# A fused transformer block on one core: DRAM layouts by partition, a last unit in another order, a tail in halves

## The chip, the cores and the metric

The kernel runs on one core of a Trainium2 chip. The number is the time of one execution on the device in microseconds (us), median over runs. A core has TensorE (PE) for matrix products, with weight loads shown as PEld, VectorE (DVE), ScalarE (ACT) and GpSimd (POOL) for everything elementwise, and SyncE (SP), which issues the DMAs here. Each works through its own queue of instructions in order; semaphores tie them together.

## The reference

The block is a feed-forward layer, attention, and the same feed-forward layer again, each on normalised tokens and added to x. The tokens are 2 x 1024 rows of 256 floats.

```python
x = x + 0.5 * ffn(layernorm(x), W1, W2, W3)
x = x + attn(layernorm(x), Wqkv, bqkv, Wo, bo)
x = x + 0.5 * ffn(layernorm(x), W1, W2, W3)

def ffn(x, W1, W2, W3):            # hidden size 1024
    hidden = silu(x @ W1.T) * (x @ W3.T)
    return fwht(hidden) @ W2.T     # Walsh-Hadamard transform over the hidden axis

def attn(x, Wqkv, bqkv, Wo, bo):   # 16 heads of 16
    k, q, v = split((x @ Wqkv + bqkv))
    scores = k q^T / 4 ;  scores = triu(scores) - 10000 * tril(ones, k=-1)
    return (softmax(scores, axis=2) applied to v) @ Wo + bo
```

## The kernel before

The 2048 tokens are cut into 4 chunks of 512 (`CH`, `NC`), a chunk into 4 tiles of 128 (`TPC`). All weights and all tokens are loaded at the start and stay on the chip. The Hadamard transform is folded into W2 once. To keep float32 accuracy a product is made of three passes (`PASSES`) over values split into a high part (rounded, made by ScalarE as a rule) and a low part (the rest, made by VectorE): `xt` for the transposed normalised tokens, `w1`, `w3`, `w2`, and `uh`, `ul` for the hidden values.

The order is written out by hand for each engine. **Head** (lines 344 to 361 on SyncE, 588 to 613 on TensorE): SyncE issues the loads one after another on one queue: chunk 0 of x, the identity, a quarter of w1 and of w3, w2, a second quarter of both, the rest, then the other chunks, wqkv, wo and small constants. TensorE multiplies zeros meanwhile (`multiply_zeros`, line 551), then transposes chunk 0 and goes on with the first products. Weight parts are split as they come in (`w13_part`, lines 887 and 1172), and VectorE does the first three stages of the transform on w2 (lines 1160 and 1165) between them.

**Feed-forward** (`feed_forward`, line 529): for each of 8 blocks `hc` of 128 hidden values `up` makes the gate and the linear product (six matmuls each, line 508), ScalarE applies silu (893), VectorE multiplies (1178), ScalarE and VectorE make `uh` (899) and `ul` (1183), and one block later `down` (523) adds twelve matmuls into `ps_down`. When a chunk is through, VectorE adds it to x (1149) and SyncE stores it (454).

**Attention**: 8 units (2 batches, 4 groups of 4 heads) with 12 steps each. In a step, `scores` (720) makes the scores of 4 heads in two pairs of banks, ScalarE takes exponentials (1035), GpSimd masks the diagonal tiles (1516), and `values` (735) multiplies with v one step later. The last unit (`body` with `last`, line 800) runs 9 slots t; between them stand the attention's end for chunk 0 and the start of the second feed-forward: transposes of attention output (`AT_SLOT`), output projection (`WO_SLOT`), transposes of normalised tokens (`norm_transposes`, `OUT_SLOT`, line 467), and behind the slots `up(NC * NH, 0, 0)`, the last `values`, and the transposes of `o_raw` (708). `att_transposes(1)` (467, from `o_now`) is the first thing that the following feed-forward does (line 854). up(0) and up(1), down(0) in the text are those of the second feed-forward's chunk 0.

Of the kernel before, what the change touches and what calls it, by code (L numbers as in the profile page):

```python
# [25 lines left out]
F32 = mybir.dt.float32  # L26
# [37 lines left out]
ZEROS_BEFORE, ZEROS_AFTER = 20, 8  # L64

# [82 lines left out]
def macaron(nc, x_d, w1t_d, w3t_d, w2t_d, wqkv_d, wo_d, bqk_d, bv_d, bo_d, had_d, ident_d, tri_d,  # L148
            after_d, count_d, floor_d, out_d):
    ctx = ExitStack()  # L150
    with ctx:
# [3 lines left out]
        def sem(name):  # L155
            return ctx.enter_context(nc.semaphore(name))
# [9 lines left out]
        def take_turns(*groups):  # L166

            made = []
            for g in groups[1:]:
# [11 lines left out]
            [("wqkv_raw", [P, ND, 3 * D], F32), ("wo_raw", [P, ND, D], F32), ("w1_raw", [P, ND, HIDDEN], F32),  # L181
             ("w2_raw", [P, NH, D], F32), ("w3_raw", [P, ND, HIDDEN], F32)],
# [94 lines left out]
        out_sent = sem("out_sent")  # L277

# [15 lines left out]
        WSPLIT = 4  # L294
# [6 lines left out]
        AT_SLOT, WO_SLOT, OUT_SLOT = 0, 2, 6  # L301
# [41 lines left out]
        def _(sp):  # L343
            x_t = x_d.rearrange("(t p) n -> p t n", p=P)
            sp.dma_start(x[:, 0:TPC, :], x_t[:, 0:TPC, :]).then_inc(ld_x[0], 16)
            sp.dma_start(ident[:], ident_d).then_inc(ld_ident, 16)
            for i, cols in enumerate((slice(0, WP), slice(WP, 2 * WP), slice(2 * WP, HIDDEN))):
# [6 lines left out]
            sp.dma_start(chunk_of(x, 1), chunk_of(x_t, 1)).then_inc(ld_x[1], 16)  # L354
            for c in range(2, NC):
                sp.dma_start(chunk_of(x, c), chunk_of(x_t, c)).then_inc(ld_x[c], 16)
            sp.dma_start(wqkv_raw[:], wqkv_d.rearrange("(c p) n -> p c n", p=P)).then_inc(ld_wqkv, 16)
            sp.dma_start(wo_raw[:], wo_d.rearrange("(c p) n -> p c n", p=P)).then_inc(ld_wo, 16)
# [93 lines left out]
            for c in range(NC):  # L452
                sp.wait_ge(res_added, RES["FF2"] + c + 1)
                sp.dma_start(chunk_of(out_d.rearrange("(t p) n -> p t n", p=P), c), chunk_of(x, c)
                             ).then_inc(out_sent, 16)
            sp.wait_ge(out_sent, 16 * NC)
# [3 lines left out]
        def _(pe):  # L460
# [39 lines left out]
            def up(k, c, hc):  # L500

                for ps, w, freed, done in ((ps_gate, w1, silu_done, gate_done), (ps_lin, w3, u_done, lin_done)):
# [41 lines left out]
            def last_down(layer, c):  # L544
                down((layer * NC + c) * NH + NH - 1, NH - 1, 0)

# [253 lines left out]
            def body(unit, par, visit, last):  # L800
# [5 lines left out]
                for t in range(NSTEP if not last else NSTEP - AHEAD):  # L806
# [24 lines left out]
                if last:  # L831

                    pe.wait_ge(xt_lo, fill_no("OUT", 0) + 1)
                    pe.wait_ge(xt_hi, fill_no("OUT", 0) + 1)
                    pe.wait_ge(ring_free, ring0 + pos)
# [29 lines left out]
            last_down(1, NC - 1)  # L865
# [3 lines left out]
        def _(act):  # L869
# [12 lines left out]
            def w13_part(n):  # L882
# [4 lines left out]
                nc.scalar.copy(w[:, 0, :, cols], raw[:, :, cols]).then_inc(w13_hi, 1)  # L887
# [24 lines left out]
            def feed_forward(layer, c, extra):  # L912
                for hc in range(NH):
# [170 lines left out]
            feed_forward(1, NC - 1, lambda hc: None)  # L1084
# [3 lines left out]
        def _(dve):  # L1088
# [78 lines left out]
            def w13_part(n):  # L1167
# [4 lines left out]
                nc.vector.tensor_tensor(w[:, 1, :, cols], raw[:, :, cols], w[:, 0, :, cols].bitcast(F32),  # L1172
# [73 lines left out]
            def feed_forward(layer, c, extra):  # L1246
                for hc in range(NH):
# [193 lines left out]
            feed_forward(1, NC - 1, following(NC - 2, None))  # L1441
            add_residual("FF2", NC - 1)
# [211 lines left out]
```

## Time and profile before

| | |
|---|---|
| median of 3 runs | 616.9 us (615.53 to 616.95) |
| the profiled execution | 616.94 us, span 615.2 us |
| PE busy | 593.1 us, 96% |
| DVE busy | 408.9 us, 66% |
| ACT busy | 287.8 us, 47% |
| POOL busy | 144.2 us, 23% |
| HBM read, written | 19.48 MB, 8.39 MB |
| packets | 26482, of which 23632 under 2 KB |

The span is the part of the execution in which the engines work; all starts in the rows count from its beginning. A busy time says how much an engine works, not whether something waits for it. That is in the chain of work that ended last, which goes from the last instruction back to what released it, and so on. TensorE's granted clock is full through the run (0.996 in the mean).

### The profile page before, as it was taken

Reading aid. Unit: us, or ns where it says so; the run is one execution under the profiler, and the core shown is the slowest. Engines: PE = TensorE matmul, PEld = TensorE weight load, DVE = VectorE, ACT = ScalarE, POOL = GpSimd, SP = SyncE. Lnnn points to the kernel's source line nnn. Section 1 sums busy time; section 2 is a strip of 40 time slices with the busy share of each in tenths; the row PEclk is TensorE's granted clock in tenths of the full one; section 3 lists DMA queues with packets and bytes.
Section 4 is the critical chain, followed back from the end, with each engine's and each line's share of the span. In section 5 each row is a group of like instructions: output and inputs, shape, how many; then the busy total and the mean of one; then the engine's idle time right before and its main releaser. Section 6 shows DMA issues by size and latency. Waiting matters only on the chain.

```text
span 615.2 us, 11638 instructions
## 1 busy us (share of the span) xinstructions
PE 593.1 (96%) x3890; PEld 402.1 (65%) x3890; DVE 408.9 (66%) x795; ACT 287.8 (47%) x440; POOL 144.2 (23%) x229
## 2 busy tenths in 40 slices
PE   8999999999989889999999999999999999999996
PEld 4778888888867534444343434444537889898885
DVE  6775665663679568888888888888643644546433
ACT  4433333323452656666666666565564332323231
POOL 1054100000355642414141424242420100100000
PEclk9999999999999989999999999999999999999999
DMA  8400000000277232212021202020000010010101
GB/s 292 157 2 1 1 0 0 1 1 1 57 209 196 54 94 62 79 29 79 26 78 26 78 26 78 26 53 1 3 0 1 2 33 2 2 34 0 35 0 35
DMA packets 26482, 28.53 MB, mean 46 GB/s; under 512 B 4176, under 2 KB 23632, under 8 KB 26448
## 3 DMA queue, kind: packets, MB, share of 16 engines
q1 hardware_dynamic: 26448, 28.08, 15.9%
q8 instruction: 21, 0.34, 0.2%
q14 instruction: 13, 0.11, 0.1%
HBM read 19.48 MB, written 8.39 MB: 45 GB/s over the span
## 4 chain that ended last, share of the span: by engine, by line
PE 84%; DVE 6%; ACT 3%; issue 2%; POOL 2%; DMA 1%; SPq 1%; DVEq 0%; POOLq 0%; ACTq 0%
PE bank L508 28%; PE pair L523 15%; PE bank L735 11%; PE pair L720 10%; PE bank L693 9%; ACT probs L1035 2%; PE bank L699 2%; PE pair L467 2%; DVE mp L1323 2%; PE pair L648 2%; PE pair L495 1%; PE bank L708 1%; POOL stage L1489 1%; PE bank L676 1%; PE bank L679 1%
## 5 line engine op out<-in xcount | busy, mean ns | idle before, releaser
L1323 DVE TENSOR_REDUCE mp<-bank 128x1 f32<-128x512 f32 (+3 forms) x304 | 183.9, 656 | 32.7 <-PE bank L699 20.2
L508 PE MATMUL bank<-xt,w 128*128 128x512 f32 (+1 forms) x768 | 187.9, 394 | 1.0 <-DVE w L1172 0.7
L1035 ACT ACTIVATE probs<-pair 128x1024 f32<-128x1024 f32 (+1 forms) x192 | 146.1, 811 | 75.3 <-PE pair L720 75.1
L508 PEld LDWEIGHTS bank<-xt,w 128*128 128x128 f32 x768 | 140.3, 189 | 29.3 <-DVE w L1172 1.1
L523 PE MATMUL pair<-w,uh 128*128 128x256 f32 x512 | 102.4, 284 | 1.6 <-DVE ul L1183 1.6
L693 PE MATMUL bank<-ks,qs 96*128 96x512 bf16 (+3 forms) x384 | 98.7, 328 | 0.8 <-DVE mp L1323 0.5
L899 ACT CAST uh<-u 128x512 fp32r<-128x512 f32 x64 | 39.7, 620 | 110.3 <-DVE u L1178 100.1
L1178 DVE TENSOR_TENSOR u<-u,bank 128x512 f32<-128x512 f32 x64 | 43.8, 684 | 70.0 <-PE bank L508 69.2
L720 PE MATMUL pair<-qs,ks 99*128 99x512 bf16 (+3 forms) x384 | 87.7, 329 | 2.2 <-ACT probs L1035 1.2
L523 PEld LDWEIGHTS pair<-w,uh 128*128 128x128 f32 x512 | 83.9, 191 | 4.5 <-DVE ul L1183 2.0
L735 PE MATMUL bank<-probs,vg 128*32 128x512 f32 (+3 forms) x768 | 83.0, 504 | 1.5 <-ACT probs L1035 1.4
L1183 DVE TENSOR_TENSOR ul<-u,uh 128x512 fp32r<-128x512 f32 x64 | 44.9, 701 | 45.6 <-ACT uh L899 45.6
L523 PE MATMUL pair<-w,ul 128*128 128x256 f32 x256 | 72.5, 283 | 0.0
L1516 POOL TENSOR_SCALAR_AFFINE_SELECT probs<-probs 128x512 f32<-128x512 f32 x64 | 40.6, 635 | 131.6 <-ACT probs L1035 131.5
L893 ACT ACTIVATE u<-bank 128x512 f32<-128x512 f32 x64 | 38.3, 598 | 70.8 <-PE bank L508 70.8
L693 PEld LDWEIGHTS bank<-ks,qs 96*128 96x128 bf16 x384 | 32.8, 97 | 58.0 <-DVE mp L1323 32.5
L720 PEld LDWEIGHTS pair<-qs,ks 99*128 99x128 bf16 x384 | 29.9, 98 | 40.3 <-ACT probs L1035 21.6
L523 PEld LDWEIGHTS pair<-w,ul 128*128 128x128 f32 x256 | 49.0, 191 | 2.5 <-issue 0.2
L1455 POOL TENSOR_SCALAR ve<-mv 128x4 f32<-128x4 f32 x12 | 2.7, 228 | 203.5 <-DVE mv L1099 203.5
L699 PE MATMUL bank<-tri_b,ident_b 128*128 128x128 bf16 x256 | 43.3, 220 | 0.0
L735 PEld LDWEIGHTS bank<-probs,vg 128*32 128x32 f32 x768 | 15.3, 108 | 28.3 <-issue 18.7
L1489 POOL TENSOR_TENSOR stage<-r,stage 128x512 bf16<-128x512 f32 x16 | 18.5, 1161 | 43.8 <-ACT stage L983 43.8
(126 smaller groups left out, 503.5 us busy)
## 6 DMA issues: line engine op xcount, KB each, us to landing
parts<-stage SPq DMA_DIRECT2D x32, 192.0 KB, 2.8
qs<-parts SPq DMA_DIRECT2D x16, 192.0 KB, 2.9
qs<-parts SPq DMA_DIRECT2D x48, 64.0 KB, 2.6
ks<-parts SPq DMA_DIRECT2D x16, 192.0 KB, 3.0
ks<-parts SPq DMA_DIRECT2D x48, 64.0 KB, 2.6
x<-in_x SPq DMA_DIRECT2D x4, 512.0 KB, 9.2
out_tokens<-x SPq DMA_DIRECT2D x4, 512.0 KB, 3.0
w_raw<-in_w2t SPq DMA_DIRECT2D x1, 1024.0 KB, 7.8
```

Source lines behind the costliest of these rows:

```text
L508: last = nc.tensor.matmul(ps[hc % 2][:], w[:, wp, d, hc * P:(hc + 1) * P], xt[:, bass.ds(c, 1), xp, d, :].rearrange("p o t -> p (o t)"), s ...
L523: last = nc.tensor.matmul(ps_down[:, t // 2, (t % 2) * D:(t % 2 + 1) * D], lhs[:, hc % 2, t * P:(t + 1) * P], w2[:, wp, hc, :], start=hc = ...
L693: last = nc.tensor.matmul(out[:, k * n:(k + 1) * n], qs[0:SROWS, par, a // TPC, h + k, (a % TPC) * P:(a % TPC + 1) * P], ks[0:SROWS, par, ...
L699: last = nc.tensor.matmul(out[:, (k + 1) * n - P:(k + 1) * n], ident_b[:], tri_b[:], start=False, stop=True, skip_group_check=True)
L720: last = nc.tensor.matmul(ps_s[p][:, hh, 0:CH - q0], ks[:, par, j // TPC, h, (j % TPC) * P:(j % TPC + 1) * P], qs[:, par, c, h, q0:CH], st ...
L735: last = nc.tensor.matmul(ps_o[VW * h:VW * (h + 1), q0:CH], vg[:, par, j, h, :], probs[:, s % RING, h, 0:CH - q0], start=j == 0, stop=j * ...
L899: nc.scalar.copy(uh[:, hc % 2, :], u[:, hc % 2, :]).then_inc(uh_done, 1)
L1035: nc.scalar.activation(probs[:, s % RING, 2 * p:2 * p + 2, 0:CH - q0], ps_s[p][:, :, 0:CH - q0], ACT.Exp, scale=SCALE).then_inc(p_done, 1)
L1178: nc.vector.tensor_tensor(u[:, hc % 2, :], u[:, hc % 2, :], ps_lin[hc % 2][:], ALU.mult).then_inc(u_done, 1)
L1183: nc.vector.tensor_tensor(ul[:, hc % 2, :], u[:, hc % 2, :], uh[:, hc % 2, :].bitcast(F32), ALU.subtract).then_inc(ul_done, 1)
L1323: nc.vector.reduce_max(mp[:, at:at + heads], src[:, 0:heads * n].rearrange("p (h n) -> p h n", n=n), AX.X).then_inc(ring_free, 1)
L1516: nc.gpsimd.affine_select(out=tile, in_=tile, compare_op=ALU.is_ge, fill=0.0, base=0, pattern=[[0, GH], [1, P]], channel_multiplier=-1).th ...
```

## The change

Three edits. The arrays in DRAM are laid out so that each partition's part of a transfer is one piece: x and the output as (chunk, partition, tile, column), w2, wqkv and wo by partition, w1 and w3 by partition and quarter. On the chip w1_raw and w3_raw get the same order. In the last unit the normalised chunk's transposes go from slot 6 to slot 5, the gate half of up(0) into slot 7, and `att_transposes(1)` from the feed-forward into the unit, ahead of the last transposes of o_raw. In the last block of the last chunk u, uh, ul are made in halves of 256 columns; the down product, the addition and the store each go by two of four tiles.

```diff
-            x_t = x_d.rearrange("(t p) n -> p t n", p=P)
-            sp.dma_start(x[:, 0:TPC, :], x_t[:, 0:TPC, :]).then_inc(ld_x[0], 16)
+            sp.dma_start(chunk_of(x, 0), x_d[0]).then_inc(ld_x[0], 16)
...
-                    sp.dma_start(raw[:, :, cols], w_d.rearrange("(c p) n -> p c n", p=P)[:, :, cols]).then_inc(loaded[i], 16)
+                    sp.dma_start(raw[:, quarters], w_d[:, quarters]).then_inc(loaded[i], 16)
...
-                    sp.dma_start(w2_raw[:], w2t_d.rearrange("(c p) n -> p c n", p=P)).then_inc(ld_w2, 16)
+                    sp.dma_start(w2_raw[:], w2t_d).then_inc(ld_w2, 16)
...
-        AT_SLOT, WO_SLOT, OUT_SLOT = 0, 2, 6
+        AT_SLOT, WO_SLOT, OUT_SLOT, UP_SLOT = 0, 2, 5, 7
...
+            for half in range(2):
+                tiles = slice(2 * half, 2 * half + 2)
+                sp.wait_ge(last_added, half + 1)
+                sp.dma_start(out_d[NC - 1, :, tiles], chunk_of(x, NC - 1)[:, tiles, :]).then_inc(out_sent, 16)
...
+            def final_down():
+
+                hc = NH - 1
+                for half in range(2):
+                    pe.wait_ge(last_ul, half + 1)
+                    for t in (2 * half, 2 * half + 1):
+                        for n, (wp, up_) in enumerate(PASSES):
+                            lhs = (uh, ul)[up_]
+                            last = nc.tensor.matmul(ps_down[:, half, (t % 2) * D:(t % 2 + 1) * D],
+                                                    lhs[:, hc % 2, t * P:(t + 1) * P], w2[:, wp, hc, :],
+                                                    start=False, stop=n == 2, skip_group_check=True)
+                    last.then_inc(last_down_done, 1)
...
                         else:
+                            if last and t == UP_SLOT:
+                                pe.wait_ge(xt_lo, fill_no("OUT", 0) + 1)
+                                pe.wait_ge(xt_hi, fill_no("OUT", 0) + 1)
+                                pe.wait_ge(ring_free, ring0 + pos)
+                                up(NC * NH, 0, 0, (0,))
...
-                    up(NC * NH, 0, 0)
+                    up(NC * NH, 0, 0, (1,))
                     values(UNITS * NSTEP - 1, NSTEP - 1, par, unit)
+                    pe.wait_ge(p_done, 2 * NSTEP * UNITS)
+                    att_transposes(1)
                     ring_item(("ot", 1, 0, 0), 1, ring0 + pos, unit, par, unit)
...
-                    if hc == 0:
+                    if hc == 0 and not (isinstance(c, int) and c == 1):
                         att_transposes(c)
...
+            for half in range(2):
+                cols = slice(half * CH // 2, (half + 1) * CH // 2)
+                act.wait_ge(last_u, half + 1)
+                nc.scalar.copy(uh[:, (NH - 1) % 2, cols], u[:, (NH - 1) % 2, cols]).then_inc(last_uh, 1)
...
+            for cols in halves:
+                nc.vector.tensor_tensor(u[:, b, cols], u[:, b, cols], ps_lin[b][:, cols], ALU.mult).then_inc(last_u, 1)
+            for half, cols in enumerate(halves):
+                dve.wait_ge(last_uh, half + 1)
+                nc.vector.tensor_tensor(ul[:, b, cols], u[:, b, cols], uh[:, b, cols].bitcast(F32), ALU.subtract
+                                        ).then_inc(last_ul, 1)
+            for half in range(2):
+                dve.wait_ge(last_down_done, half + 1)
+                xc = chunk_of(x, NC - 1)[:, 2 * half:2 * half + 2, :]
+                nc.vector.tensor_tensor(xc, xc, ps_down[:, half, :].rearrange("p (a n) -> p a n", a=2), ALU.add
+                                        ).then_inc(last_added, 1)
...
-        "x": np.ascontiguousarray(np.asarray(L0_attn_x).reshape(TOKENS, D)),
+        "x": np.ascontiguousarray(np.asarray(L0_attn_x).reshape(NC, TPC, P, D).transpose(0, 2, 1, 3)),
```

How this moves TensorE's instructions at the end of the last unit, from the scores of slot 7 on (qs,ks are scores, probs,vg values, xt,w the up product, o_raw and o_now the two kinds of transposes). Before:

```order
1138 L720 MATMUL pair<-qs,ks 128x256 [waits p_done]
...
1142 L735 MATMUL bank<-probs,vg 32x384 [waits p_masked,p_done]
...
1148 L735 MATMUL bank<-probs,vg 32x256 [waits p_masked,p_done]
1149 L735 MATMUL bank<-probs,vg 32x256 x3
1150 L508 MATMUL bank<-xt,w 128x512 [waits ring_free,silu_done,xt_hi,xt_lo]
1151 L508 MATMUL bank<-xt,w 128x512 x5
1152 L508 MATMUL bank<-xt,w 128x512 [waits u_done]
1153 L508 MATMUL bank<-xt,w 128x512 x5
1154 L735 MATMUL bank<-probs,vg 32x128 [waits p_masked,p_done]
1156 L708 MATMUL bank<-ident,o_raw 128x128 [waits o_copied,ring_free]
1158 L467 MATMUL pair<-ident,o_now 128x128 [waits xt_hi,o_taken,xt_lo,o_copied,p_done,ring_free]
1160 L508 MATMUL bank<-xt,w 128x512 [waits silu_done]
```

And in the changed kernel:

```order
1138 L737 MATMUL pair<-qs,ks 128x256 [waits p_done]
...
1142 L512 MATMUL bank<-xt,w 128x512 [waits ring_free,silu_done,xt_hi,xt_lo]
1143 L512 MATMUL bank<-xt,w 128x512 x5
1144 L752 MATMUL bank<-probs,vg 32x384 [waits p_masked,p_done]
...
1150 L752 MATMUL bank<-probs,vg 32x256 [waits p_masked,p_done]
1151 L752 MATMUL bank<-probs,vg 32x256 x3
1152 L512 MATMUL bank<-xt,w 128x512 [waits u_done]
1153 L512 MATMUL bank<-xt,w 128x512 x5
1154 L752 MATMUL bank<-probs,vg 32x128 [waits p_masked,p_done]
1156 L470 MATMUL pair<-ident,o_now 128x128 [waits xt_hi,xt_lo,o_taken,p_done]
1158 L725 MATMUL bank<-ident,o_raw 128x128 [waits o_copied,ring_free]
1160 L512 MATMUL bank<-xt,w 128x512 [waits xt_lo,xt_hi,o_copied,silu_done,p_done,ring_free]
```

The first six up matmuls have moved ahead of the values 32x384, and the o_now transposes ahead of those of o_raw.

The earlier place, slot 5 of the same unit on TensorE (xn is the normalised chunk). Before:

```order
1124 L720 MATMUL pair<-qs,ks 128x512 [waits p_done]
1126 L720 MATMUL pair<-qs,ks 128x512 [waits p_done]
1128 L735 MATMUL bank<-probs,vg 32x512 [waits p_done]
1130 L467 MATMUL bank<-ident,xn 128x128 [waits xn_done]
1132 L720 MATMUL pair<-qs,ks 128x384 [waits p_done]
```

And in the changed kernel:

```order
1124 L470 MATMUL bank<-ident,xn 128x128 [waits xn_done]
1126 L737 MATMUL pair<-qs,ks 128x512 [waits p_done]
1128 L737 MATMUL pair<-qs,ks 128x512 [waits p_done]
1130 L752 MATMUL bank<-probs,vg 32x512 [waits p_done]
1132 L737 MATMUL pair<-qs,ks 128x384 [waits p_done]
```

The xn transposes have moved ahead of one slot's scores and values.

VectorE's end of the program, before:

```order
546 L1178 TENSOR_TENSOR u<-u,bank 128x512 [waits lin_done,silu_done]
547 L1183 TENSOR_TENSOR ul<-u,uh 128x512 [waits uh_done]
548 L1149 TENSOR_TENSOR x<-x,pair 128x512 [waits down_done]
549 L1149 TENSOR_TENSOR x<-x,pair 128x512
550 L151 UNCONDITIONAL_BRANCH
```

And in the changed kernel:

```order
546 L1474 TENSOR_TENSOR u<-u,bank 128x256 [waits lin_done,silu_done]
547 L1474 TENSOR_TENSOR u<-u,bank 128x256
548 L1477 TENSOR_TENSOR ul<-u,uh 128x256 [waits last_uh] x2
549 L1482 TENSOR_TENSOR x<-x,pair 128x512 [waits last_down_done] x2
550 L152 UNCONDITIONAL_BRANCH
```

u and ul are two instructions of half the width each, and each addition waits for its own half of the product.

## Rows read from the trace of the kernel before

**Rows 1.** Shares of the chain that ended last, by engine (page, part 4).

```profile
PE 84%; DVE 6%; ACT 3%; issue 2%; POOL 2%; DMA 1%; SPq 1%; DVEq 0%; POOLq 0%; ACTq 0%
```

**Rows 2.** Chain in order of time, head: start us, us, what.

```profile
0.81 3.56 DMA x<-in_x
...
16.86 1.22 DVE w L1172 x2
...
18.12 3.02 PE bank L508 x12
```

**Rows 3.** Chain in order of time, tail.

```profile
606.75 0.70 DVE u L1178
...
607.47 0.63 ACT uh L899
...
608.12 0.70 DVE ul L1183
...
608.87 1.70 PE pair L523 x12
```

**Rows 4.** Windows: share of DMA and GB/s are the last two columns; engines' busy us ahead.

```profile
15.00:16.00 1.00, 1.00 (x6) 0.84 (x5) 1.00 (x2) 0.00 (x0) 0.00 (x0) 1.00 1.10 346
...
18.00:19.00 1.00, 0.88 (x4) 0.74 (x5) 1.00 (x3) 0.01 (x1) 0.00 (x0) 1.00 1.05 391
```

**Rows 5.** Timeline, head: start us, us, engine, line, operation, out<-in, count, idle before.

```profile
1.26 6.90 PE L551 MATMUL bank<-stage 128*128 128x512 bf16 x20 [1.26 <-DVE stage L1192]
...
2.83 0.47 SPq L351 DMA_DIRECT2D w_raw<-in_w2t  x1
...
9.70 0.59 ACT L930 CAST xt<-pair 128x512 fp32r<-128x512 f32 x1 [1.35 <-PE pair L562]
...
11.52 1.22 DVE L1160 TENSOR_TENSOR v_all<-w_raw 128x1024 f32<-128x1024 f32 x1
```

**Rows 6.** Timeline, last unit of the attention and what follows, all engines.

```profile
449.54 1.68 DVE L1109 TENSOR_SCALAR xn<-x,mv,rstd 128x256 f32<-128x256 f32 x4 [0.93 <-POOL rstd L1457]
...
451.92 1.94 ACT L1035 ACTIVATE probs<-pair 128x1024 f32<-128x1024 f32 x2 [0.27 <-PE pair L720]
...
453.93 0.63 POOL L1516 TENSOR_SCALAR_AFFINE_SELECT probs<-probs 128x512 f32<-128x512 f32 x1 [3.83 <-ACT probs L1035]
...
454.92 1.06 PE L735 MATMUL bank<-probs,vg 128*32 128x512 f32 x8
...
457.06 0.85 PE L735 MATMUL bank<-probs,vg 128*32 128x384 f32 x8 [0.40 <-ACT probs L1035]
...
461.80 0.42 PE L735 MATMUL bank<-probs,vg 128*32 128x128 f32 x8
...
463.02 0.63 PE L708 MATMUL bank<-ident,o_raw 128*128 128x128 f32 x4 [0.80 <-ACT o_raw L1045]
...
464.25 1.09 PE L467 MATMUL pair<-ident,o_now 128*128 128x128 f32 x8 [0.61 <-DVE num L1348]
...
466.47 0.69 DVE L1183 TENSOR_TENSOR ul<-u,uh 128x512 fp32r<-128x512 f32 x1 [0.69 <-ACT uh L899]
...
467.94 0.28 PE L523 MATMUL pair<-w,uh 128*128 128x256 f32 x1
```

**Rows 7.** DMA issues (page, part 6): KB each, median us from issue to landing.

```profile
qs<-parts SPq DMA_DIRECT2D x48, 64.0 KB, 2.6
...
out_tokens<-x SPq DMA_DIRECT2D x4, 512.0 KB, 3.0
w_raw<-in_w2t SPq DMA_DIRECT2D x1, 1024.0 KB, 7.8
```

**Rows 8.** Timeline, tail: the two additions.

```profile
610.60 1.28 DVE L1149 TENSOR_TENSOR x<-x,pair 128x512 f32<-128x512 f32 x2 [1.78 <-PE pair L523]
```

**Rows 9.** Groups by line and form, whole run: busy us, mean ns | idle.

```profile
L1348 DVE TENSOR_TENSOR num<-bank,em 128x256 f32<-128x256 f32 x16 | 6.7, 418 | 0.0
...
L962 ACT CAST sides<-sides_f 128x256 fp32r<-128x256 f32 x1 | 0.4, 403 | 0.0
```

More of the change, by code:

```diff
@@ L64 @@
 ZEROS_BEFORE, ZEROS_AFTER = 20, 8
+WSPLIT = 4
 STEPS = [(c, j, max(0, j * P - c * CH)) for c in range(2) for j in range(KT) if j * P < (c + 1) * CH]
@@ L293, in macaron @@
         RES = {"FF": 0, "FF2": NC}
-        WSPLIT = 4
         WP = HIDDEN // WSPLIT
@@ L498, in output_projection, with up @@
                 last.then_inc(wo_done, 1)
-            def up(k, c, hc):
-                for ps, w, freed, done in ((ps_gate, w1, silu_done, gate_done), (ps_lin, w3, u_done, lin_done)):
+            def up(k, c, hc, sides_of=(0, 1)):
+                both = ((ps_gate, w1, silu_done, gate_done), (ps_lin, w3, u_done, lin_done))
+                for ps, w, freed, done in [both[side] for side in sides_of]:
                     if not isinstance(k, int) or k >= 2:
@@ L886, in w13_part @@
                 cols = slice((n // 2) * WP, (n // 2 + 1) * WP)
-                nc.scalar.copy(w[:, 0, :, cols], raw[:, :, cols]).then_inc(w13_hi, 1)
+                nc.scalar.copy(w[:, 0, :, cols], raw[:, n // 2]).then_inc(w13_hi, 1)
             def gate(k, hc):
@@ L910, in downs_before, with feed_forward @@
                     eng.wait_ge(down_done, c + (RES["FF"], RES["FF2"])[layer])
-            def feed_forward(layer, c, extra):
-                for hc in range(NH):
+            def feed_forward(layer, c, extra, blocks=NH):
+                for hc in range(blocks):
                     k = (layer * NC + c) * NH + hc
@@ L1083, in _ @@
                 feed_forward(1, c, following(c + 1))
-            feed_forward(1, NC - 1, lambda hc: None)
+            feed_forward(1, NC - 1, lambda hc: None, NH - 1)
+            gate(2 * NC * NH - 1, NH - 1)
+            downs_before(act, 1, NC - 1, NH - 1)
+            for half in range(2):
+                cols = slice(half * CH // 2, (half + 1) * CH // 2)
+                act.wait_ge(last_u, half + 1)
+                nc.scalar.copy(uh[:, (NH - 1) % 2, cols], u[:, (NH - 1) % 2, cols]).then_inc(last_uh, 1)
         @block.vector
@@ L1244, in _, with feed_forward @@
                 dve.wait_ge(ld_x[c], 16)
-            def feed_forward(layer, c, extra):
-                for hc in range(NH):
+            def feed_forward(layer, c, extra, blocks=NH):
+                for hc in range(blocks):
                     k = (layer * NC + c) * NH + hc
@@ L1440, in _ @@
                 feed_forward(1, c, following(c - 1, c + 1))
-            feed_forward(1, NC - 1, following(NC - 2, None))
-            add_residual("FF2", NC - 1)
+            feed_forward(1, NC - 1, following(NC - 2, None), NH - 1)
+            halves = [slice(half * CH // 2, (half + 1) * CH // 2) for half in range(2)]
+            b = (NH - 1) % 2
+            dve.wait_ge(silu_done, 2 * NC * NH)
+            dve.wait_ge(lin_done, 2 * NC * NH)
+            for cols in halves:
[9 more added lines that the diff above has]
+                                        ).then_inc(last_added, 1)
         @block.gpsimd
@@ L1635, with by_partition, by_quarter @@
     bqkv = np.asarray(L0_attn_bqkv)
+    def by_partition(w):
+        return np.ascontiguousarray(w.reshape(-1, P, w.shape[1]).transpose(1, 0, 2))
+    def by_quarter(w):
+        return np.ascontiguousarray(by_partition(w).reshape(P, ND, WSPLIT, -1).transpose(0, 2, 1, 3))
     arrays = {
-        "x": np.ascontiguousarray(np.asarray(L0_attn_x).reshape(TOKENS, D)),
-        "w1t": np.ascontiguousarray(np.asarray(L0_ffn_W1).T),
-        "w3t": np.ascontiguousarray(np.asarray(L0_ffn_W3).T),
-        "w2t": np.ascontiguousarray(np.asarray(L0_ffn_W2).T),
-        "wqkv": np.ascontiguousarray(np.asarray(L0_attn_Wqkv)),
-        "wo": np.ascontiguousarray(np.asarray(L0_attn_Wo)),
+        "x": np.ascontiguousarray(np.asarray(L0_attn_x).reshape(NC, TPC, P, D).transpose(0, 2, 1, 3)),
+        "w1t": by_quarter(np.asarray(L0_ffn_W1).T),
+        "w3t": by_quarter(np.asarray(L0_ffn_W3).T),
+        "w2t": by_partition(np.asarray(L0_ffn_W2).T),
+        "wqkv": by_partition(np.asarray(L0_attn_Wqkv)),
+        "wo": by_partition(np.asarray(L0_attn_Wo)),
         "bqk": np.ascontiguousarray(bqkv[:2 * D].reshape(4, P).T),
```

35 lines of the change are left out of this document (16 added, 19 removed).

## The prediction

> **What bounds the kernel now.** I read the chain that ended last first, since it alone says which engine a saved microsecond must come from. TensorE holds 84% of it, VectorE 6%, ScalarE 3%, DMA 1% [rows 1]. So an edit pays only in three places: before TensorE's work becomes continuous, where TensorE pauses, and behind its last matmul. The chain in order of time shows the first. The load of the first chunk of tokens holds the chain from 0.81 us for 3.56 us, then it runs through VectorE and GpSimd, and at 16.86 VectorE still splits weights (1.22 us for two) before TensorE goes on at 18.12 [rows 2]. From there the chain is TensorE to the attention. Second comes the last attention unit (449 to 468 us), third the tail from 606.75 us on, where each engine waits for the one before [rows 3].
>
> **The change, part 1: loads as one piece per partition.** Pieces of tokens and w2 were 1 KB (256 floats), of wqkv 3 KB; now all are 2 to 8 KB. What is this worth? Loads are issued in order on one queue, so by counting bytes the slice 15 to 16 us moves tokens in 1 KB pieces (346 GB/s) and 18 to 19 wqkv in 3 KB pieces (391) [rows 4]. That is 13% more. The first chunk is 524 KB, 1.5 us at 346 and 1.34 at 391: 0.17 us. A quarter as many pieces may also shorten the start of that transfer, which these rows don't separate; for it I add 0.13. I take 0.3 us, bounds 0 (the 3.56 us hold 2.1 of fixed time beside 1.5 of data, and only the fixed part may count) and 0.75 (the data part halved).
> The gain is passed on only up to a cap. TensorE first multiplies 20 blocks of zeros, 1.26 + 6.90 = 8.16 us, whatever the loads do, and 8 transposes (1.09 us to the last result, as at 464.25 [rows 6]) must follow before ScalarE's copy, now at 9.70 [rows 5]. It can come at 9.2 at best, so at most 0.5 us of an earlier load goes on. Is anything else late next on VectorE? It needs w2 at 11.52 [rows 5]; w2 lands at 2.83 + 7.8 = 10.63 [rows 5, 7]. That cover is 0.9 us and does not shrink if loads are faster. The other loads are hidden: VectorE's queue, with w1's and w3's second quarter at 16.86 [rows 2], decides when TensorE goes on at 18.12. **Head: -0.3 us.**
> The rate deserves a second look, since the row 15:16 holds 346 GB/s for 1 KB pieces. The page "DMA: Bandwidth & Descriptors" of the Trainium skill (Specifications) puts line rate at pieces of 512 B and up, and the HBM side's limit for a core at about 358 GB/s. By that, 1 KB pieces are already at the limit and the head gains nothing; the row at 391 GB/s speaks against the limit of 358.
>
> **Part 2: the last unit.** TensorE's order changes in three places: the transposes of the normalised chunk go one slot forward (before the scores of slot 5), the six gate matmuls go into slot 7, and the transposes of chunk 1's attention go ahead of those of o_raw.
> - Are the transposes ready a slot earlier? xn is done at 449.54 + 1.68 = 451.22, and the scores of slot 5, whose first results ScalarE takes at 451.92, begin right then [rows 6]. So no wait, but these scores come 0.85 us later, as long as the eight transposes hold the engine (464.25 to 465.10). ScalarE then ends its two exponentials at 454.7 instead of 453.86; GpSimd's mask (0.63, now from 453.93) ends at 455.46, and the values of that step start at 455.5 instead of 454.92: 0.6 late [rows 6]. The scores between were held back by the transposes before and aren't any more.
> - With the gate in slot 7, TensorE does scores (455.91 + 0.6 = 456.5, 0.43), then six matmuls (twelve take 3.02 us to the last result [rows 2], 2.75 without the 0.27 that the result takes: 1.38 for six) and is at 458.3. The pause of 0.40 ahead of the values at 457.06 is gone [rows 6]. From those values to the end of the twelve matmuls it was 457.06 to 461.80, 4.74 us; without six of them 3.36, less some 0.2 in which it waited for exponentials that are now done. So the last values start at 461.5 instead of 461.8. GpSimd and ScalarE have their results for them before 461. **-0.3.**
> - Behind the last values: ScalarE copies o_raw (0.6), TensorE sat until 463.02, did four transposes, then waited for VectorE, did eight transposes from 464.25 (1.09 to the result, 0.85 of its time) and began up(1) at 465.10 [rows 6]. Now the eight stand in the first of these waits, so up(1) starts 0.85 us sooner behind the values; it ends at about 466.6 and down(0) would follow. But down(0) needs ul, and the chain copy, transposes, VectorE, GpSimd, VectorE (u), ScalarE (uh), VectorE (ul) is unchanged: ul was done at 466.47 + 0.69 = 467.16, and with the last values 0.3 earlier at 466.86, so down(0) starts at 466.9 instead of 467.94 [rows 6]. Of the 1.04, 0.3 came with the values. **-0.7.** After it TensorE is continuous, so this stays.
> Both ends for part 2: if the late results of slot 5 come back as a pause behind the gate as well, the last values start 0.4 late instead of 0.3 early, and 0.3 is left; if the 0.6 by which those values are late is hidden, 1.6. I take 1.0, by the rows.
>
> **Part 3: the tail in halves.** Now: product 606.75, uh 607.47, ul 608.12, twelve matmuls 608.87 (1.70 us to the last result) [rows 3], then two additions of 1.28 together, 610.60 to 611.88, then the store [rows 8]. A half of the VectorE work is 128x256 elements, 0.417 us by the row of that form, with a second one 0.33 behind; ScalarE's 128x256 copy to the same type takes 0.403, and I take 0.41 (0.62 whole) [rows 3, 9].
> - u: 606.75 to 607.17, second half 607.50. uh: 607.20 to 607.61, second 607.94. ul: 607.64 to 608.07, second 608.40.
> - Matmuls start at 608.12. Twelve take 1.43 one after another, so six take 0.72, and 0.27 pass to the result: halves are done at 609.11 and 609.83 (the second ul is early enough).
> - Additions: 609.14 to 609.83, and 609.86 to 610.55. The last store is issued 1.33 us earlier. If halves cost as much as wholes, only 0.6 is left; that is the lower bound.
> - The last store is 256 KB. The store of 512 KB took 3.0 us to landing [rows 7], of which 524 KB at 346 GB/s are 1.5; half of that goes, 0.75. The first half, issued 0.7 us ahead, is through by then. Lower bound: a load of 64 KB takes 2.6 [rows 7], so perhaps only 0.3 goes; upper bound 0.9.
> **Tail: -1.33 - 0.75 = -2.1**, from -0.9 to -2.4. The stores of the chunks before are far from the end and hidden by TensorE's work.
> On the store's fixed part: the Trainium skill's page "DMA: Bandwidth & Descriptors" (Anatomy of one DMA) gives 2.0 us plus bytes at 436 GB/s, by which halving saves 0.6 and the sum would be 0.15 us less. This store's own landing of 3.0 us is near that formula's 3.2.
>
> **The sum.** The profiled execution took 616.94 us, 615.2 of them the span; the 1.7 around it don't change. 616.94 - 0.3 - 1.0 - 2.1 = 613.5. That execution lies at the median of the runs (616.9), so the forecast stands for the median too.
>
> **Rivals.**
> - A. Larger pieces give nothing: the load of 3.56 us is made of fixed time, and the store's landing also keeps its fixed part (0.3 instead of 0.75 less). For it: a 64 KB load takes 2.6, a 192 KB one little more. Against it: 346 against 391 GB/s [rows 4]. 616.94 - 1.0 - 1.33 - 0.3 = 614.3. The page's 512 B rule leads to the same zero in the head.
> - B. The last unit gives nothing or less: the late exponentials of slot 5 pass through masks and values and eat what filling the pauses brings. For it: ScalarE's results are what TensorE waits for here. Against it: the eight transposes fill a wait of 0.8 us in any case. 616.94 - 0.3 - 2.1 - 0.2 = 614.3. With A as well 615.1.
> - C. Slower: pieces of 4 and 8 KB, each wholly for one partition, load one engine's path at a time and the rate in the head falls. Place: the first 2.16 MB (x0, ident, w1, w3, w2), which now take from about 2.0 to 10.63 us, 250 GB/s. Beyond 11.52 VectorE waits for w2. The gains behind are 3.1 us and the cover is 0.9, so the kernel is slower from about 12.7 us for these bytes, under 170 GB/s. At half of today's rate w2 lands at 19.3, 7.8 late: 616.94 + 7.8 - 3.1 = 621.6. Against it: the row with 3 KB pieces is the fastest of the head.
> - D. The change doesn't do what it says: halves cost nearly what wholes do and wait for each other at each handover. 0.6 instead of 1.33 in the tail: 614.3. Against it: the 128x256 row.
>
> **How the numbers follow.** Forecast 0.60, A 0.15, B 0.11, D 0.08, A with B 0.03, C 0.03. The bounds of the forecast's own terms give 616.94 - 0.5 - 1.6 - 2.4 = 612.4 at one end, and the runs before lie up to 1.4 us apart, so 612.2. At the other end A, B and D all lie at 614.3, and with half of that spread and A with B beside them I go to 615.3. 0.3% is 1.85 us, about what a measurement of this kernel tells from no change: faster means under 615.05. The forecast, A, B and D lie below, A with B beside it. Faster 0.86, within 0.3% 0.11, slower 0.03.
>
> **What would show it.** In the changed kernel's trace: the first statistics on VectorE at 4.1 instead of right behind 0.81 + 3.56 = 4.37 and TensorE's continuous work from about 17.8; in the last unit no pause ahead of the values of slot 7, the eight o_now transposes before the four of o_raw, down(0) at 1.0 us less plus the head; from the start of the last product to the last addition's end 3.8 us instead of 5.13; the last store to landing 2.25. The forecast is wrong if the statistics start no earlier (A, C), if down(0) gains under 0.5 us behind the head (B), or if the last product to the last addition takes over 4.3 us (D).

## The result and the profile after

The changed kernel takes 612.6 us (median of 6 runs, 612.27 to 614.13), the kernel before 615.59 beside it (6 runs, 615.41 to 616.95): 3.0 us less, ratio 0.9949, 95% interval 0.9934 to 0.9963. The two profiled executions took 616.94 and 614.13 us, with spans of 615.2 and 612.3; both lie 1.3 to 1.5 us above their medians. Runs of most kernels here fall into two groups some 1.5 us apart, and both profiled executions are of the upper one, with the same dip of the granted clock to a mean of 0.83 between 220 and 230 us (so it is not full throughout, whatever the mean of 0.996 suggests), and can be compared with each other.

The chain that ended last, by engine, hardly differs from [rows 1]:

```profile
PE 84%; DVE 6%; ACT 3%; issue 2%; POOL 2%; DMA 1%; SPq 1%; POOLq 0%; ACTq 0%; DVEq 0%
```

The chain in order of time, head and tail (start us, us, what), for [rows 2] and [rows 3]:

```profile
0.81 3.22 DMA x<-in_x
...
16.55 1.22 DVE w L1199 x2
...
17.81 3.02 PE bank L512 x12
```

```profile
606.03 0.43 DVE u L1474
...
606.54 0.42 ACT uh L1111
...
606.98 0.44 DVE ul L1477
...
607.46 1.71 PE pair L559 x12
...
609.20 0.69 DVE x L1482
```

The first chunk of tokens lands 0.34 us sooner, and TensorE goes on at 17.81 instead of 18.12. From the last product to the end of the last addition it is 606.03 to 609.89, 3.86 us, where it was 606.75 to 611.88, 5.13 [rows 3, 8]. From there to the end of the span it was 3.32 us and is 2.41.

The timeline of the last unit, for [rows 6]:

```profile
455.46 1.06 PE L752 MATMUL bank<-probs,vg 128*32 128x512 f32 x8 [0.30 <-ACT probs L1056]
...
456.82 1.64 PE L512 MATMUL bank<-xt,w 128*128 128x512 f32 x6
458.39 0.85 PE L752 MATMUL bank<-probs,vg 128*32 128x384 f32 x8
...
460.08 1.65 PE L512 MATMUL bank<-xt,w 128*128 128x512 f32 x6
461.66 0.43 PE L752 MATMUL bank<-probs,vg 128*32 128x128 f32 x8
462.02 1.09 PE L470 MATMUL pair<-ident,o_now 128*128 128x128 f32 x8
...
462.95 0.60 PE L725 MATMUL bank<-ident,o_raw 128*128 128x128 f32 x4
...
464.15 3.06 PE L512 MATMUL bank<-xt,w 128*128 128x512 f32 x12 [0.60 <-DVE num L1375]
...
466.37 0.69 DVE L1210 TENSOR_TENSOR ul<-u,uh 128x512 fp32r<-128x512 f32 x1 [0.69 <-ACT uh L920]
...
467.12 0.39 PE L527 MATMUL pair<-w,uh 128*128 128x256 f32 x1
```

The pause of 0.40 ahead of the values 128x384 is gone, but there is a new one of 0.30 ahead of the values one step earlier. The last values start at 461.66, before 461.80, and down(0) at 467.12, before 467.94. But the whole unit runs 0.18 us earlier in this execution (the values of three steps before at 450.10 instead of 450.28), so up to the last values its new order has gained nothing. The 0.60 ahead of up(1) have stayed. From the last values to down(0) it is 5.46 us instead of 6.14.

The load side, from the page (KB, median us to landing) and from the windows of one microsecond (GB/s last), for [rows 4] and [rows 7]:

```profile
out_tokens<-x SPq DMA_DIRECT2D x3, 512.0 KB, 2.6
w_raw<-in_w2t SPq DMA_DIRECT2D x1, 1024.0 KB, 8.5
```

```profile
4.00:5.00 1.00, 1.00 (x4) 0.30 (x2) 0.95 (x3) 0.00 (x0) 0.00 (x0) 1.00 0.64 107
...
15.00:16.00 1.00, 1.00 (x6) 0.84 (x5) 1.00 (x2) 0.07 (x1) 0.00 (x0) 1.00 1.01 414
18.00:19.00 1.00, 1.00 (x5) 0.82 (x5) 1.00 (x2) 0.00 (x0) 0.00 (x0) 1.00 0.99 406
```

Once under way, loads run faster than before (414 against 346 GB/s), but between 4 and 5 us less is moved. The same window of the kernel before:

```profile
4.00:5.00 1.00, 1.00 (x4) 0.30 (x2) 0.60 (x2) 0.00 (x0) 0.00 (x0) 1.00 0.75 195
```

w2 lands 8.5 us after an issue at 2.67, at 11.2; before it was 10.6. That is late even for this layout; the spread over the executions stands below.

So the 2.9 us between the two spans are: 0.31 in the head, 0.68 behind the last values, 1.27 in the chain of the tail and 0.91 behind the last addition, 3.17 in all, less 0.3 that differ between the executions in the stretches which both kernels share.

### The profile page after: what moved, and what is told of

Read it like the earlier page. It is cut to its first block, busy times and chain, and to the rows that moved or that the text cites. A ratio compares the mean times of both kernels' runs of the same rounds, so it can differ in the third digit from the quotient of the medians.

```text
span 612.3 us, 11643 instructions
## 1 busy us (share of the span) xinstructions
PE 593.2 (97%) x3890; PEld 401.6 (66%) x3890; DVE 408.7 (67%) x797; ACT 287.9 (47%) x441; POOL 144.9 (24%) x229
## 4 chain that ended last, share of the span: by engine, by line
PE 84%; DVE 6%; ACT 3%; issue 2%; POOL 2%; DMA 1%; SPq 1%; POOLq 0%; ACTq 0%; DVEq 0%
PE bank L512 28%; PE pair L527 14%; PE bank L752 11%; PE pair L737 10%; PE bank L710 9%; ACT probs L1056 2%; PE bank L716 2%; PE pair L470 2%; DVE mp L1350 2%; PE pair L665 2%; PE pair L498 1%; PE bank L725 1%; POOL stage L1530 1%; PE bank L693 1%; PE bank L696 1%
## 5 line engine op out<-in xcount | busy, mean ns | idle before, releaser
L527 PE MATMUL pair<-w,uh 128*128 128x256 f32 x504 | 100.8, 284 | 0.8 <-DVE ul L1210 0.8
L527 PEld LDWEIGHTS pair<-w,uh 128*128 128x128 f32 x504 | 82.5, 191 | 3.8 <-DVE ul L1210 1.3
```

Of the source, the lines that this page charges most:

```text
L527: last = nc.tensor.matmul(ps_down[:, t // 2, (t % 2) * D:(t % 2 + 1) * D], lhs[:, hc % 2, t * P:(t + 1) * P], w2[:, wp, hc, :], start=hc = ...
```

## The experiments

All times are medians beside runs of the kernel before in the same batch; the difference to that is given with them. Differences of a few tenths between medians are small evidence, and the stretches of the traces carry the argument.

**Each part alone.** The first kernel has the new layouts only, the second the last unit only, the third the tail only, the fourth from the last unit only the move of the o_now transposes:

```diff
 e1_layout: all of the layout edits; slots, att_transposes and tail as before
 e2_unit:   -AT_SLOT, WO_SLOT, OUT_SLOT = 0, 2, 6
            +AT_SLOT, WO_SLOT, OUT_SLOT, UP_SLOT = 0, 2, 5, 7      and att_transposes(1) ahead
 e3_tail:   the last block, last down, last addition and last store in halves, store in 1 KB pieces
 e4_at_first:
                    up(NC * NH, 0, 0)
                    values(UNITS * NSTEP - 1, NSTEP - 1, par, unit)
+                   pe.wait_ge(p_done, 2 * NSTEP * UNITS)
+                   att_transposes(1)
                    ring_item(("ot", 1, 0, 0), 1, ring0 + pos, unit, par, unit)
```

> The DRAM layout alone (tokens, weights, output), last unit and tail as before. Theory: the tokens' first chunk lands 0.3 us sooner (3.2 us after issue instead of 3.56), TensorE's continuous work starts at 17.8 instead of 18.12, and the last store of 512 KB in 4 KB pieces saves a further 0.3 us, so 0.6 us in all, near 615.0. The weights land later than before (w2 11.2 instead of 10.6) but behind their cover. Rival: the head's gain in the changed kernel came from run to run differences of the loads; then VectorE's first statistics stay at 4.4 here and the time is that of before.

> The last unit's new order alone, layouts and tail as before. Theory: down(0) of the second feed-forward starts 0.65 us sooner than before (467.3 instead of 467.94), all of it behind the last values; the last values start at 461.8 as before. The kernel gains 0.6 to 0.7 us, 614.9. Rival (my forecast's step): the last values start 0.3 us sooner as well and down(0) 1.0 us sooner.

> The halves in the last block alone (product, split, down, addition, store), layouts and last unit as before; the last store has 1 KB pieces. Theory: from the last product to the last addition's end 3.86 us instead of 5.13, and from there to the end of the span 2.4 to 2.6 instead of 3.3: 1.27 + 0.8 = 2.1 us, 613.5. Rival: the store's gain needs the new layout's longer pieces; then the part behind the last addition stays above 2.9 and the whole gains 1.6.

> Only the transposes of chunk 1's attention ahead of those of o_raw; the normalised chunk's transposes in slot 6 and the whole up product behind the slots, as before; layouts and tail as before. Theory: this one move makes the whole gain of the last unit, 0.65 us (down(0) at 467.3), near 614.95. Rival: the gate in slot 7 contributes and this kernel gains less than 0.4.

| kernel | us | to the kernel before | ratio, 95% interval |
|---|---|---|---|
| layouts alone | 614.83 | -0.43 | 0.9993 (0.9984 to 1.0002) |
| last unit alone | 614.64 | -0.62 | 0.9988 (0.9979 to 0.9997) |
| tail alone | 613.30 | -1.96 | 0.9967 (0.9957 to 0.9977) |
| o_now transposes alone | 614.68 | -0.58 | 0.9992 (0.9983 to 1.0001) |

0.43 + 0.62 + 1.96 = 3.01, and all three together bring 2.99: as far as these medians can tell, the parts don't touch each other. The interval of the layouts alone includes no change at all, as does that of the o_now transposes alone.

In the kernel with the tail alone it is 605.14 to 608.98 from the last product to the last addition's end, 3.84 us, and 2.62 us from there to the end of the span. So the rival of its expectation, that the store's gain needs the longer pieces, fell.

TensorE's timeline of the last unit alone, and of the o_now transposes alone:

```profile
456.86 0.85 PE L735 MATMUL bank<-probs,vg 128*32 128x384 f32 x8
...
460.13 0.43 PE L735 MATMUL bank<-probs,vg 128*32 128x128 f32 x8
...
465.58 0.39 PE L523 MATMUL pair<-w,uh 128*128 128x256 f32 x1
```

```profile
460.07 0.42 PE L735 MATMUL bank<-probs,vg 128*32 128x128 f32 x8
...
465.52 0.39 PE L523 MATMUL pair<-w,uh 128*128 128x256 f32 x1
```

From the last values to down(0) both need 5.45 us. The two moves by slots bring nothing: with them the last values start at 460.13, without them at 460.07, in executions whose heads ended at 17.97 and 18.02. The theory held for this stretch, my forecast's extra 0.3 us fell.

The layouts alone show how much of the head's gain is the layout's. The chain's head there:

```profile
0.81 3.48 DMA x<-in_x
...
18.04 3.02 PE bank L506 x12
```

Only 0.08 us of the 0.31. Both its expectations (0.3 sooner, or nothing) missed: the truth lies between, and needed more executions.

**Which load does what.** One kernel with new pieces for tokens and output alone, one with new pieces for the weights alone:

```diff
 e5_x_only: sp.dma_start(chunk_of(x, 0), x_d[0]) and out_d[c], but
            w_d.rearrange("(c p) n -> p c n", p=P)[:, :, cols] for w1 and w3; w2, wqkv, wo likewise
 e6_w_only: sp.dma_start(raw[:, quarters], w_d[:, quarters]); w2, wqkv, wo by partition, but
            x_t = x_d.rearrange("(t p) n -> p t n", p=P)
```

> Tokens and output with one piece per partition, weights with the old 1 to 3 KB pieces; last unit and tail as before. Until now the first chunk landed 3.56, 3.42, 3.59 and 3.46 us after its issue with 1 KB pieces and 3.22 and 3.48 with 4 KB pieces. Theory: 4 KB pieces bring 0.1 to 0.2 us in the mean, and the rest of the head's gain in the changed kernel was the spread of the first load; here 3.3 to 3.45, w1's first quarter at 6.3 to 7.0 as with the old layout, the kernel at 614.8. Rival: the first chunk gains 0.3 from its pieces and the longer pieces of the weights behind it cost it in the layout kernel; then 3.2 here.

> Weights with one piece per partition, tokens and output as before; last unit and tail as before. Theory: the longer pieces of the weights make the weights land later, w1's first quarter at 7.3 to 7.6 instead of 6.3 to 7.0, w2 about 11, but nobody waits for them, so the time is that of before, 615.3. Rival: the longer pieces of the tokens made them late; then w1 lands at 6.3 to 7.0 here. If w2 lands behind VectorE's need (11.5), the kernel is slower.

They took 614.96 (-0.43; ratio 0.9994, 0.9985 to 1.0003) and 615.25 us (-0.14; 0.9997, 0.9985 to 1.0008), where 614.8 and 615.3 were expected; neither interval excludes no change. ScalarE's first copies of w1, which wait for their loads, in the tokens kernel and in the weights kernel:

```profile
6.18 1.36 ACT L885 CAST w<-w_raw 128x512 fp32r<-128x512 f32 x2 [4.10 <-DMA w_raw<-in_w1t]
```

```profile
6.77 0.62 ACT L887 CAST w<-w_raw 128x512 fp32r<-128x512 f32 x1 [4.69 <-DMA w_raw<-in_w1t]
...
8.62 0.62 ACT L887 CAST w<-w_raw 128x512 fp32r<-128x512 f32 x1 [1.22 <-DMA w_raw<-in_w3t]
```

Of the fourteen profiled executions (those of the following experiments with them), the seven with old weight pieces have that copy at 6.18 to 6.99 us, the seven with new ones at 6.77 to 7.82. Where the tokens have new pieces, the two kinds are well apart (6.18 to 6.37 against 7.24 to 7.82), so it is the weights' own longer pieces that make them late, as expected. The weights kernel by itself shows it less well: its 6.77 lies among the old ones and under the 7.3 to 7.6 that I had written down; only its second copy, of w3, waits until 8.62. How a transfer that moves bytes faster once it runs can land later is not shown. What is seen is a gap behind the first chunk: between 5 and 6 us the kernels with long weight pieces move 170 to 242 GB/s, those with short ones 256 to 354.

The first chunk, issue to landing, over all executions profiled with the load in one piece: with 1 KB pieces 3.56, 3.42, 3.59, 3.46 and 3.60 us, mean 3.53; with 4 KB pieces 3.22, 3.48, 3.41, 3.36, 3.35, 3.29 and 3.36, mean 3.35. The layout is worth 0.17 us there, give or take 0.1 (each group spreads over 0.2 us or more, and they overlap), and the changed kernel's own profile caught the best of the seven.

w2 lands 10.5 to 11.2 us from the span's start in the seven executions with new weight pieces, 0.04 to 0.8 us ahead of VectorE's first work on it, and 10.2 to 11.0 in the five with old pieces and the first chunk in one load, 0.5 to 1.2 us ahead. In the mean w2 comes 0.3 us later and the time to spare falls from 1.0 to 0.6 us.

**The store and the halves.** The changed kernel with one last store, and with whole products and splits:

```diff
 e7_one_store:
+            sp.wait_ge(last_added, 2)
+            sp.dma_start(out_d[NC - 1], chunk_of(x, NC - 1)).then_inc(out_sent, 16)
...
 e8_whole_ops:
+            act.wait_ge(last_u, 1)
+            nc.scalar.copy(uh[:, (NH - 1) % 2, :], u[:, (NH - 1) % 2, :]).then_inc(last_uh, 1)
...
+            nc.vector.tensor_tensor(u[:, b, :], u[:, b, :], ps_lin[b][:], ALU.mult).then_inc(last_u, 1)
+            dve.wait_ge(last_uh, 1)
+            nc.vector.tensor_tensor(ul[:, b, :], u[:, b, :], uh[:, b, :].bitcast(F32), ALU.subtract).then_inc(last_ul, 1)
```

> The changed kernel, but the last chunk goes out in one store of 512 KB behind the second addition. Theory: the halved store is worth 0.4 us beside the new layout, since a store of 512 KB lands in 2.7 with 4 KB pieces and one of 256 KB in 2.2 with 1 KB pieces; 613.0 against 612.5. Rival (my forecast): 0.75 us, 613.3.

> The changed kernel, but product, uh and ul of the last block are whole (128x512) and only the down product, the additions and the store go by halves. Theory: halves of the three elementwise steps bring 0.27 + 0.2 + 0.26 = 0.7 us of the tail's 1.27, so the way from the last product to the last addition's end is 4.55 instead of 3.86 and the time 613.2. Rival: the second half is what counts, and it follows the first by a whole copy of ScalarE, so halving brings under 0.4; then 4.2.

They took 612.94 us (-2.45; ratio 0.9963, 0.9949 to 0.9977) and 613.23 us (-2.16; 0.9965, 0.9953 to 0.9977). The chain's end with one store, and with whole operations:

```profile
604.11 0.43 DVE u L1472
...
607.26 0.69 DVE x L1480
```

```profile
605.76 0.70 DVE u L1470
...
606.54 0.63 ACT uh L1109
...
607.19 0.70 DVE ul L1472
...
607.94 1.71 PE pair L559 x12
...
609.67 0.69 DVE x L1476
```

With whole operations the way from the last product to the last addition's end is 605.76 to 610.36, 4.60 us: the halves of the three elementwise steps bring 0.74 of the 1.27, the halves of the down product and of its addition 0.53. The theory held (its 0.7; the medians, beside their kernels before, show 0.83). With one store 3.05 us pass from the last addition's end (607.95) to the end of the span (611.0), with two 2.41. The stores' own times to landing, of the layouts alone (four whole ones) and of the tail alone (1 KB pieces):

```profile
out_tokens<-x SPq DMA_DIRECT2D x4, 512.0 KB, 2.7
```

```profile
out_tokens<-x SPq DMA_DIRECT2D x2, 256.0 KB, 2.2
```

From the last addition's end to the end of the span it is 3.32 us in the kernel before, 3.02 with the layouts alone, 2.62 with the tail alone. So halving is worth 0.64 to 0.70 us, the longer pieces 0.21 to 0.30. By the trace it lies nearer to the 0.75 of the forecast than to the 0.4 that I expected here; the medians of two batches, 612.94 and 612.6, show 0.34, and beside their kernels before 0.54.

**A better version.** If down(0) waits for the chain from the last values on, that chain can be cut; if the first statistics wait for the tokens, half a chunk may do; if the last store is paid by size, a quarter is cheaper.

```diff
 e9_chain:
-                out = ps_ring[bank]
+                out = ps_ring[bank] if bank < RING else ps_down[:, 0, :]
...
-                    ring_item(("ot", 1, 0, 0), 1, ring0 + pos, unit, par, unit)
+                    ring_item(("ot", 1, 0, 0), RING, ring0 + pos, unit, par, unit)
...
-            pe.wait_ge(ring_free, RING_TOTAL)
...
                 if last:
+                    gate(NC * NH, 0)
                     copy_o(unit, 1)
...
+                    if last and n == 1:
+                        product(NC * NH, 0)
...
-            dve.wait_ge(o_done, UNITS * 2 + 1)      # now behind hidden_lo of block 32
...
 e10_x0_halves:
+            for half in range(2):
+                tiles = slice(2 * half, 2 * half + 2)
+                sp.dma_start(x[:, tiles, :], x_d[0, :, tiles]).then_inc((ld_x[0], ld_x0b)[half], 16)
+ZEROS_BEFORE, ZEROS_AFTER = 18, 8                   # and the old pieces for weights
 e11_thirds:
+            for n, tiles in enumerate((slice(0, 2), slice(2, 3), slice(3, 4))):
```

> The changed kernel, with the chain before down(0) cut: the last transposes of o_raw go to another pair of banks, so that up(1) need not wait for VectorE; silu of block 32 stands ahead of ScalarE's last copy of o_raw, its product ahead of VectorE's work on these transposes, and ul of block 32 no longer waits for GpSimd's last product. Theory: in the changed kernel down(0) waits for that chain (ul done at 467.06, down at 467.12) and TensorE for VectorE (0.60 us); with both gone TensorE runs through, up(1) starts 0.6 us sooner and down(0) too, at 466.5 on that kernel's clock: 0.6 us, 612.0. Rival: the chain isn't the limit but up(1)'s own time, and ScalarE's table load stays in the way; then under 0.2.

> The changed kernel, but weights with the old pieces, the first chunk of tokens in two loads of 256 KB with the statistics of two tiles behind each, and 18 instead of 20 blocks of zeros. Theory: the first statistics start at 3.7 instead of 4.2, but the second pair waits for the second load at about 4.2, so the statistics end 0.3 us sooner (5.2 on VectorE) and TensorE's continuous work starts at 17.6 instead of 17.9: 612.3. Rival: the second load lands later than the whole did, since it is a further issue of 0.4 us; then no gain or a loss of 0.2.

> The changed kernel, but the second half's addition and store go by single tiles. Theory: the last store is 128 KB instead of 256 and lands 0.3 us sooner after its issue (half of the 0.65 that halving brought), the two additions take 0.75 instead of 0.69 us: 0.2 to 0.25 us less, 612.3. Rival: SyncE needs 0.4 to 0.5 us for each issue and the third store waits for it; then nothing.

> The three edits e9, e10 and e11 together. Theory: they act in three places and add up, 0.6 + 0.3 + 0.2 = 1.1 us below the changed kernel, 611.4. Rival: what of e10 and e11 turns out as nothing is missing here too, 612.0.

| kernel | us | to the kernel before | ratio, 95% interval |
|---|---|---|---|
| chain cut | 611.92 | -3.48 | 0.9940 (0.9925 to 0.9955) |
| first chunk in halves | 612.34 | -3.06 | 0.9956 (0.9941 to 0.9971) |
| last additions and stores by tile | 612.55 | -2.85 | 0.9957 (0.9941 to 0.9972) |
| all three | 611.55 | -3.85 | 0.9938 (0.9925 to 0.9951) |

The timeline with the chain cut:

```profile
461.31 0.60 ACT L913 ACTIVATE u<-bank 128x512 f32<-128x512 f32 x1
461.50 0.43 PE L752 MATMUL bank<-probs,vg 128*32 128x128 f32 x8
461.86 1.09 PE L470 MATMUL pair<-ident,o_now 128*128 128x128 f32 x8
461.94 0.69 DVE L1206 TENSOR_TENSOR u<-u,bank 128x512 f32<-128x512 f32 x1 [7.23 <-ACT u L913]
...
462.79 0.60 PE L725 MATMUL pair<-ident,o_raw 128*128 128x128 f32 x4
463.15 2.99 PE L512 MATMUL bank<-xt,w 128*128 128x512 f32 x12
...
464.02 0.63 DVE L1211 TENSOR_TENSOR ul<-u,uh 128x512 fp32r<-128x512 f32 x1
...
465.98 0.28 PE L527 MATMUL pair<-w,uh 128*128 128x256 f32 x1
```

silu and product now lie beside the last values, ul is done at 464.65, and TensorE has no pause. From the last values to down(0) it is 4.48 us instead of 5.46. That is 1.0 us, more than the 0.6 expected. From the o_raw transposes to up(1) it is 0.36 instead of 1.20: the pause of 0.60 began only when their result was through, and those 0.24 have gone with it. The rest is up(1) itself, 2.83 instead of 2.97 to down(0), which no longer waits for ul. The median shows 0.5 of it (3.48 below the kernel before, against 2.99); its six runs spread over 1.6 us, and the fastest three of each kernel (611.4 against 612.4) are 1.0 apart. How the 1.0 divides among the three moves of this kernel is read from the trace alone; none was run by itself.

With the first chunk in halves the chain's head goes another way:

```profile
3.18 7.80 DMA w_raw<-in_w2t
...
11.01 1.22 DVE v_all L1192
...
17.63 3.02 PE bank L515 x12
```

The statistics start at 3.56, and TensorE goes on at 17.63, 0.2 to 0.3 us sooner than in the other changed kernels, as expected. But VectorE now waits 0.20 us for w2, which was issued at 3.18 instead of 2.67 and landed at 10.98, even with the old pieces: in this execution the cover that I had counted on is used up. In the kernel with all three edits, with the same head, w2 landed at 10.1 and nothing waited. In the median the halves bring nothing that can be told (3.06 against 2.99).

Single tiles in the last store don't pay. The rows of that kernel's stores:

```profile
out_tokens<-x SPq DMA_DIRECT2D x1, 256.0 KB, 2.0
out_tokens<-x SPq DMA_DIRECT2D x2, 128.0 KB, 2.0
```

128 KB land in 2.0 us, exactly as 256 KB do. The last addition ends at 608.44, the span at 611.1, 2.66 us later and not 2.41, because three issues stand one behind the other on SyncE: the last one begins 0.1 us behind the last addition and takes 0.46 us, where the changed kernel's last takes 0.33. The rival of that expectation held. All three together are the fastest version here, 611.55 us where 611.4 was expected. Beside the kernel before that is 0.9 us more than the changed kernel gains; its tail still carries the single tiles (2.8 us from the last addition's end to the end of the span). The version without them wasn't run.

## Why the prediction was right or wrong

I forecast 613.5 us and 3.4 us less; it is 612.6 and 3.0 us less, in the range and on the side that was given 0.86. (The chances of the four outcomes on that side add up to 0.94; the prediction doesn't say where the other 0.08 went.) Two errors offset each other in part here, and that is luck: the gain was forecast 0.4 us too large, and the starting point was 1.3 us too high. Against the profiled execution the forecast of 613.5 stands beside 614.13. By its steps:

- **Head, -0.3.** In the profile -0.31, but that is one execution. Over all executions the load of the first chunk gains 0.17 us, and the 0.43 of the kernel with layouts alone leaves 0.13 to 0.22 beside the store's part. The term that failed is the 0.13 for a shorter start of the transfer: nothing of it is seen, though the spread of the loads leaves 0.1 us open. The 0.17 worked out from the rates (346 against 391 GB/s) was the whole.
- **The cover for w2.** "That cover is 0.9 us and does not shrink if loads are faster" was wrong. In the profile of the changed kernel w2 landed at 11.2 us and VectorE takes it at 11.21, 0.04 us to spare; over the seven executions with new weight pieces it is 0.6 in the mean. It shrinks from both sides: VectorE asks sooner, and w2 comes later. I had taken the rate in the middle of a long stretch of loads for the time to landing of an early one. It cost nothing here. Rival C had the place right and the size wrong: in the mean the first weights are copied 0.9 us later and w2 lands 0.3 later, not 8.
- **The 512 B rule.** The page "DMA: Bandwidth & Descriptors" of the Trainium skill (Specifications) puts line rate at pieces of 512 B and up, and the limit for a core at the HBM at about 358 GB/s. The window of 15 to 16 us, in which tokens are loaded, shows 345 to 353 in the five kernels with 1 KB pieces and 406 to 422 in the nine with 4 KB pieces. So for this kernel, alone on its core, the measurement decides against both the limit and full rate at 1 KB. For the time it mattered 0.17 us.
- **Last unit, -1.0.** Measured 0.62 alone, 0.68 behind the last values in the profile. The -0.7 for the o_now transposes was right to a few hundredths, with its reason: up(1) starts 0.81 us sooner behind the last values (I had 0.85), and down(0) gets 0.68 of it, since it waits for ul. The -0.3 for the slots was wrong. Its largest term is the six matmuls at 1.38: they hold TensorE for 1.57 and 1.58 (456.82 to 458.39, 460.08 to 461.66), twice that is 3.15, where twelve in one piece held it for 2.95:

```profile
458.85 3.02 PE L508 MATMUL bank<-xt,w 128*128 128x512 f32 x12
```

  Between two down products, in the feed-forward's steady course, twelve hold it for 2.75 in the chain of the kernel before, that is 1.38 for six:

```profile
561.22 2.75 PE bank L508 x12
```

  So a block of up matmuls among scores and values costs 0.2 us more than its matmuls. The single starts show it at both ends (460.08, 460.41, 460.64, 460.87, 461.11, 461.33, then the values at 461.66): 0.33 us for the first and the last, 0.23 for those between. The forecast moved six matmuls and left out the second 0.2. The rest of the 0.3 is small: the values that wait for the late exponentials and their mask (at 455.46, behind the new pause of 0.30) are 0.7 late where I had worked out 0.6, and the 0.2 us of waits that I took off behind the gate gave 0.1.
- **Tail, -1.33 - 0.75.** Measured 1.27 and 0.91, and 1.96 for the tail alone with old pieces. The chain of halves came out within 0.06 us at each step. The store has two parts: 0.64 to 0.70 for half the bytes, where I had 0.75, and 0.21 to 0.30 for longer pieces, which I had left out of the tail though the same ratio stood in the head. The page "DMA: Bandwidth & Descriptors" of the Trainium skill (Anatomy of one DMA) gives 2.0 us plus bytes at 436 GB/s for DMAs that GpSimd issues. Carried over as an estimate to these stores, which SyncE issues, that is 0.6 for halving, near the measured 0.64 to 0.70; but 128 KB and 256 KB, 0.3 apart by it, both landed in 2.0 us.
- **The sum.** -0.17 - 0.62 - 1.27 - 0.91 is -2.97. Too much by 0.13, 0.38 and 0.06, and too little by 0.16: that makes the 0.4 by which I forecast too much.
- **The median.** The profiled execution of before was at the median of the three runs that I had; over more runs it is 1.3 us above. A forecast built on it should have said that three runs don't fix the median to a microsecond.

## What to carry to other kernels

A saved wait is worth what the next chain behind it leaves: the transposes moved into a gap let TensorE start its next block 0.81 us sooner, the block behind it got 0.68, and taking away the two waits that were left brought 1.0 more in the trace. Before a block of matmuls is cut in two to fill a pause, count what the extra block costs at its ends (here 0.2 us). Halves pay at the end of a program, where every engine waits for the one before (here 1.27 us of 5.13), until the fixed part of a store and the time of its issues are reached.

## What was not expected of the hardware

Tokens in pieces of 4 KB per partition were loaded at 406 to 422 GB/s, those in 1 KB pieces at 345 to 353. For wqkv no such gain is seen between 18 and 19 us (386 with 6 KB pieces in the weights kernel, 391 with 3 KB pieces before). Yet weights in pieces of 2 to 8 KB landed later (the first copied at 6.77 to 7.82 us, against 6.18 to 6.99), with a gap behind the first chunk in which less is moved; why is open. A store of 512 KB landed in 3.0 us with 1 KB pieces and 2.6 to 2.7 with 4 KB pieces, one of 256 KB in 2.2 and 2.0 to 2.1, and one of 128 KB in 2.0.
